# First feed-forward of a two-layer gated block: the grid as integers from ScalarE with the first bias, and VectorE's steps of a pair in another order

### What is the reference?

```python
def float2fix(x, mantissa_bits):        # multiples of 2^-8
    s = jnp.float32(2.0 ** mantissa_bits)
    q = jnp.round(x * s) / s
...
h = jnp.einsum('bsd,df->bsf', x, w1) + b1      # 256 -> 1024
h = float2fix(h, MANT_BITS)
h = pwlin_gelu_basic(h, MANT_BITS, MANT_BITS)  # linear between knots 0.25 apart
h = float2fix(h, MANT_BITS)
out = jnp.einsum('bsf,fd->bsd', h, w2) + b2    # 1024 -> 256
return float2fix(out, MANT_BITS)
```

### What does the change do?

ScalarE now multiplies by 256, adds 256 times the first bias (a per-feature column, hence one instruction for each half) and writes 32-bit integers; the GELU evaluations read these with a scale of 2^-8. TensorE's bias matmuls, the rows and constants they needed (two small loads, three small VectorE steps, one GpSimd step) go. VectorE's loop has its steps in another order.

```diff
             def to_grid(g):
...
-                act.activation(aB[:, g % 2, :, :], H[:, g % 2, :, :], ACT.Identity,
-                               bias=small[:, 18:19]).then_inc(grid_ready, 1)
+                for f in range(2):
+                    col = 2 * (g % PAIRS) + f
+                    ins = act.activation(aB[:, g % 2, f, :].bitcast(I32), H[:, g % 2, f, :], ACT.Identity, scale=256.0,
+                                         bias=b1_grid[:, col:col + 1])
+                ins.then_inc(grid_ready, 1)
...
+                act.activation(b1_grid[:, :], PS[:, 5, 320:328], ACT.Copy, scale=256.0).then_inc(b1_ready, 1)
...
-                    act.activation(g0B[:, g % 2, :, :], kB[:, g % 2, :, :], ACT.Gelu,
+                    knot = kB[:, g % 2, :, :].bitcast(I32)
+                    act.activation(g0B[:, g % 2, :, :], knot, ACT.Gelu, scale=2.0 ** -8).then_inc(gelu_ready, 1)
+                    act.activation(kB[:, g % 2, :, :], knot, ACT.Gelu, scale=2.0 ** -8,
                                    bias=small[:, 16:17]).then_inc(gelu_ready, 1)
-                    act.activation(kB[:, g % 2, :, :], kB[:, g % 2, :, :], ACT.Gelu,
-                                   bias=small[:, 17:18]).then_inc(gelu_ready, 1)
...
             for g in range(NB_PAIRS + LAG):
                 r = NC + g // PAIRS + 1
+                if 1 <= g <= NB_PAIRS:
+                    rises(g - 1)
                 if g < NB_PAIRS:
-                    segment(g)
+                    knots(g)
+                if 1 <= g <= NB_PAIRS:
+                    weigh(g - 1)
+                if g < NB_PAIRS:
+                    offsets(g)
                     if g % PAIRS == PAIRS - 1 and g > PAIRS:
                         ffn_residual(g // PAIRS - 1)
...
                 if 1 <= g <= NB_PAIRS:
-                    interpolate(g - 1)
+                    quantise(g - 1)
                 if 2 <= g <= NB_PAIRS + 1:
                     low_half(g - 2)
...
-                if 1 <= g <= NB_PAIRS:
-                    quantise(g - 1)
...
                 for f in range(2):
-                    if g < NB_PAIRS:
-                        pe.matmul(H[:, g % 2, f, :].rearrange("p (a b) -> p a b", a=4),
-                                  bias_hl, bcast(pick_row[:, 2 * (g % PAIRS) + f, :].unsqueeze(1), [P, 4, P]),
-                                  start=True, stop=False)
```

More of the change, by code:

```diff
@@ L15 @@
 P = 128
-GRID8 = 1.5 * 2.0 ** 15
-GRID0 = 1.5 * 2.0 ** 23
 STEP = 0.25
@@ L99, in flamingo_gated_two_layers @@
         biasT = sb("biasT", [P, NBR])
+        b1_grid = sb("b1_grid", [P, 8])
         ident = sb("ident", [P, P])
@@ L158, in flamingo_gated_two_layers @@
         bias_rows = take(0, P)
-        b1_rows = take(0, P)
         wq1_raw = take(0, KD, D)
@@ L245, in flamingo_gated_two_layers @@
         bq_hl = bq_pad[:, :, 0:KEYS]
-        pick_row = w_hi[:, 5, :, :, :].rearrange("p a b c -> p (a b c)").rearrange("p (r n) -> p r n", n=P)
         minus_ident = w_hi[:, 6, 1, 0, 0:P]
-        bias_hl, bias_hi = w_hi[:, 6, 0, 0, 0:P], w_hi[:, 6, 0, 1, 0:P]
         gD = view(0, 2, 2, 512)
@@ L301, in flamingo_gated_two_layers @@
         par_ready = sem("par_ready")
-        pick_ready = sem("pick_ready")
+        b1_ready = sem("b1_ready")
         vblk_zeroed = sem("vblk_zeroed")
@@ L328, in flamingo_gated_two_layers @@
         shift_ready = sem("shift_ready")
-        bias_split = sem("bias_split")
         knot_ready = sem("knot_ready")
@@ L447, in flamingo_gated_two_layers @@
         block = ctx.enter_context(nc.Block())
-        N_CTX, N_V0, N_LATER = 2, 4, 9
+        N_CTX, N_V0, N_LATER = 2, 4, 7
         PLACES = [(j, h) for j in range(KJ) for h in range(HH) if KEYS * h < min(P * (j + 1), HK) and KEYS * (h + 1) > P * j]
@@ L479, in _ @@
                 later(bias_rows[at_row - 4:at_row - 2, :], rows(src))
-            for row in (0, 32):
-                later(b1_rows[row:row + 8, :], rows(b1_0))
             load_x(3)
@@ L593, in low_parts @@
                     ins.then_inc(w_lo_ready, 1)
-            pool.tensor_tensor(pick_row, bcast(ident[:, 0:8].unsqueeze(2), [P, 8, P]),
-                               bcast(ident[:, 32:40].unsqueeze(2), [P, 8, P]), ALU.add).then_inc(pick_ready, 1)
             power(0)
@@ L833, in _ @@
             act.activation(minus_ident, ident[:, :], ACT.Copy, scale=-1.0).then_inc(minus_ready, 1)
+            act.wait_ge(b1_ready, 1)
             to_grid(0)
@@ L1004, in x_lo @@
                                   ALU.subtract).then_inc(xlo_ready, 1)
[L1007 to L1010, removed]
+            link(dve.memset(small[:, 16:17], STEP))
             dve.wait_ge(consts_made, 7)
@@ L1026, in _ @@
             stats(2)
[L1028 to L1033, removed]
             def split_queries():
@@ L1098, in _ @@
                 if c == 0:
-                    split_first_bias()
                     split_queries()
@@ L1106, in _, with knots @@
             dve.wait_ge(late_split, 3)
-            def segment(g):
-                a, k = aB[:, g % 2, :, :], kB[:, g % 2, :, :]
+            def knots(g):
                 dve.wait_ge(grid_ready, g + 1)
@@ L1115, in segment, with offsets @@
                     dve.wait_ge(quant_ready, g - 1)
-                dve.tensor_scalar(k.bitcast(I32), a.bitcast(I32), -STEP_UNITS, None,
+                dve.tensor_scalar(kB[:, g % 2, :, :].bitcast(I32), aB[:, g % 2, :, :].bitcast(I32), -STEP_UNITS, None,
                                   ALU.bitwise_and).then_inc(knot_ready, 1)
+            def offsets(g):
+                a = aB[:, g % 2, :, :]
                 dve.wait_ge(knot_ready, g + 1)
@@ L1122, in _, with rises @@
             offset_at = [0, 0]
-            def interpolate(g):
+            def rises(g):
                 k = kB[:, g % 2, :, :]
@@ L1128, in interpolate, with weigh @@
                 dve.tensor_tensor(k, k, g0B[:, g % 2, :, :], ALU.subtract).then_inc(rise_ready, 1)
+            def weigh(g):
+                k = kB[:, g % 2, :, :]
                 dve.wait_ge(dve_chain, offset_at[g % 2])
@@ L1185, in _ @@
                         attended(NC - 1)
+                        stats(NC + 2)
+                    if g == 2:
+                        shifts(NC + 2, 2)
                 if 1 <= g <= NB_PAIRS:
-                    interpolate(g - 1)
+                    quantise(g - 1)
                 if 2 <= g <= NB_PAIRS + 1:
                     low_half(g - 2)
[L1190 to L1193, removed]
-                if 1 <= g <= NB_PAIRS:
-                    quantise(g - 1)
-                    if g == 1:
-                        stats(NC + 3)
+                if g == 1:
+                    stats(NC + 3)
                 if g == NB_PAIRS + 2:
@@ L1681, in hidden @@
                     pe.wait_ge(e_gelu, 2 * (g - NB_PAIRS - 1))
-                if g == 0:
-                    pe.wait_ge(bias_split, 1)
-                    pe.wait_ge(pick_ready, 1)
                 for f in range(2):
-                    if g < NB_PAIRS:
-                        pe.matmul(H[:, g % 2, f, :].rearrange("p (a b) -> p a b", a=4),
-                                  bias_hl, bcast(pick_row[:, 2 * (g % PAIRS) + f, :].unsqueeze(1), [P, 4, P]),
-                                  start=True, stop=False)
                     for k in range(KD):
                         w = [a[:, u % RING, 0, k, P * f:P * f + P] for a in (w_hi, w_lo)]
-                        ins = split_mm(H[:, g % 2, f, 0:P * n], w, xT(r, k, P * first, P * n), k == 0 and g >= NB_PAIRS,
+                        ins = split_mm(H[:, g % 2, f, 0:P * n], w, xT(r, k, P * first, P * n), k == 0,
                                        k == KD - 1)
```

### What did one profiled run look like?

The page is one execution under the profiler, slowest core; times in us unless marked ns, Lnnn a source line. Parts: engine busy times, 40 slices in busy tenths (PEclk is TensorE's granted clock), DMA queues, the critical chain, the costliest instruction groups (busy, mean ns, idle before and its releaser), DMA issues.

```text
span 509.3 us, 8629 instructions
## 1 busy us (share of the span) xinstructions
PE 479.0 (94%) x3258; PEld 407.4 (80%) x3258; DVE 383.8 (75%) x771; ACT 258.0 (51%) x396; POOL 147.5 (29%) x123
## 2 busy tenths in 40 slices
PE   6999999999999999999999759999999999999991
PEld 4777789898887777777777528988999998999991
DVE  4799999899998867979778896557667575748441
ACT  2667788776865654555546314344434443444120
POOL 4364100010001202212013127115072827354253
PEclk9999999999999999999999979999999999999997
DMA  6523000000000001210311543035364737372041
GB/s 209 157 83 73 24 2 1 0 1 1 1 2 0 24 19 42 84 54 31 125 42 42 167 134 98 18 72 143 105 137 145 154 105 164 94 168 47 1 42 20
DMA packets 37166, 36.06 MB, mean 71 GB/s; under 512 B 6458, under 2 KB 35974, under 8 KB 36998
## 3 DMA queue, kind: packets, MB, share of 16 engines
q1 hardware_dynamic: 30665, 27.65, 17.6%
q0 software_dynamic: 6144, 7.66, 9.1%
q10 hardware_dynamic: 317, 0.21, 0.1%
HBM read 27.70 MB, written 8.39 MB: 71 GB/s over the span
## 4 chain that ended last, share of the span: by engine, by line
PE 65%; DVE 23%; issue 6%; ACT 3%; DMA 2%; POOL 1%; DVEq 0%; ACTq 0%; POOLq 0%
PE PS L1477 14%; PE PS L1478 14%; PE PS L1479 14%; PE PS L1893 5%; PE PS L1837 4%; PE PS L1750 3%; DVE tmp L1139 3%; DVE tmp L1128 3%; DVE hT_lo L1147 3%; PE PS L1497 3%; PE PS L1902 3%; DVE tmp L1116 1%; DVE xn L995 1%; DVE nmaxC L1170 1%; DVE tmp L1119 1%
## 5 line engine op out<-in xcount | busy, mean ns | idle before, releaser
L1477 PE MATMUL PS<-w_hi,hT_hi 128*128 128x256 f32 x384 | 110.3, 287 | 0.1
L1479 PE MATMUL PS<-w_hi,hT_lo 128*128 128x256 f32 x384 | 108.6, 283 | 0.0
L1478 PE MATMUL PS<-w_lo,hT_hi 128*128 128x256 f32 x384 | 108.6, 283 | 0.0
L939 ACT ACTIVATE tmp<-PS,biasT 128x512 f32<-128x512 f32 (+1 forms) x80 | 43.8, 600 | 111.0 <-PE PS L1479 111.0
L664 POOL DMA_INDIRECT out<-tmp,dst_idx x32 | 55.8, 1744 | 99.5 <-DVE tmp L1433 92.8
L1477 PE MATMUL PS<-xT_hi,w_hi 128*128 128x512 f32 (+1 forms) x224 | 81.1, 362 | 0.4 <-DVE xT_lo L1003 0.4
L1478 PE MATMUL PS<-xT_lo,w_hi 128*128 128x512 f32 (+1 forms) x224 | 80.7, 360 | 0.0
L1479 PE MATMUL PS<-xT_hi,w_lo 128*128 128x512 f32 (+1 forms) x224 | 80.5, 359 | 0.0
L1477 PEld LDWEIGHTS PS<-w_hi,hT_hi 128*128 128x128 f32 x384 | 73.4, 191 | 3.3 <-issue 2.3
L1478 PEld LDWEIGHTS PS<-w_lo,hT_hi 128*128 128x128 f32 x384 | 73.5, 191 | 0.8
L1479 PEld LDWEIGHTS PS<-w_hi,hT_lo 128*128 128x128 f32 x384 | 73.5, 191 | 0.0
(11 more groups left out here) (261 smaller groups left out, 865.8 us busy)
## 6 DMA issues: line engine op xcount, KB each, us to landing
w_raw<-in_L_ffn_w SPq DMA_DIRECT2D x72, 256.0 KB, 3.3
residual<-in_x SPq DMA_DIRECT2D x4, 512.0 KB, 5.5
out<-residual SPq DMA_DIRECT2D x3, 512.0 KB, 4.5
normed_rows<-xn SPq DMA_DIRECT2D x3, 512.0 KB, 2.9
kv<-in_L_ffn_b SPq DMA_DIRECT2D x1, 1024.0 KB, 6.6
tmp<-in_L_xattn_Wq SPq DMA_DIRECT2D x2, 256.0 KB, 5.6
out<-residual SPq DMA_DIRECT2D x2, 256.0 KB, 5.1
normed_rows<-xn SPq DMA_DIRECT2D x2, 256.0 KB, 4.0
```

What stands on the lines that cost most here:

```text
L939: act.activation(gD[:, G % 2, f, 0:P * n], H[:, G % 2, f, 0:P * n], ACT.Gelu, bias=biasT[:, col:col + 1]).then_inc(e_gelu, 1)
L1477: pe.matmul(o, lh, rh, start=start, stop=False, skip_group_check=skip)
L1478: pe.matmul(o, lh, rl, start=False, stop=False, skip_group_check=skip)
L1479: return pe.matmul(o, ll, rh, start=False, stop=stop, skip_group_check=skip)
```

### What were the times without the change?

| | before |
|---|---|
| median of 3 runs | 511.42 us |
| profiled execution's own span | 509.3 us |
| first feed-forward | from about 45 to 158 us |
| busy over the span | TensorE 94%, VectorE 75%, ScalarE 51%, GpSimd 29% |
| ScalarE waiting for a pair's hidden product, 56 to 158 us | 0.2 us |
| ScalarE waiting for a weighted pair, 56 to 158 us | 6.6 us |
| VectorE waiting for the output copy, 56 to 158 us | 2.6 us |

### What was predicted before the run?

The prediction took VectorE to bound the first feed-forward, with TensorE nearly full: 0.50 us a pair, 7.4 us at most over some fifteen pairs, about three quarters arriving, 5.4 us, gave 506.0 us, range 503.0 to 509.0.

### What happened to the run time?

The edit saved 1.9% of the run time.

The kernel after takes 501.86 us (median of 4 runs, 501.61 to 501.92), the kernel before 511.34 us in the same runs: a ratio of 0.9813, 95% interval 0.9801 to 0.9824. That is 9.5 us less, where 5.4 us were forecast, and 1.1 us under the low end of the range. The profiled execution of after has a span of 500.1 us.

What follows compares the result with a forecast made beforehand.

Steps and rivals of the forecast that it cites:

- VectorE sets the pace before the change: First feed-forward, sixteen pairs of hidden blocks, about 45 to 158 us: VectorE sets the pace at 6.27 us a pair.
- Three steps of a pair wait for the step just ahead of them: VectorE's offsets, weighting and knots lose 0.50 us a pair; reordering brings the pair from 6.27 to 5.78 us.
- TensorE alone would hold the gain back: First feed-forward: TensorE, busy 15.00 of 15.00 us, must follow; losing two bias matmuls saves it 0.46 us a pair.
- ScalarE's two half-width grid writes: First feed-forward: ScalarE needs a tenth or two of a microsecond more a pair, mostly hidden, being busy 12.77 of 15.00 us.
- Not all will arrive ... I count on about three quarters, 5.4 us: First feed-forward: of 7.4 us at most, about three quarters arrive, 5.4 us, because of chunk-end waits and a nearly full TensorE.
- 7.4 us at most: First feed-forward: upper limit of the gain from VectorE's shorter pairs, over some fifteen pairs.
- the waits at the chunk ends: At each chunk's end VectorE waits for the output copy behind TensorE; a reason for the discount, not sized separately.
- ScalarE making the Gelu pair late, 514.5 us: First feed-forward: dearer grid writes delay VectorE's rises, 0.2 us on sixteen pairs, giving 514.5 us; chance of slower 0.05.

### Why was the prediction right about the mechanism and too small in its sum?

The kernel went from 511.34 to 501.86 us. The main cause: two engines, VectorE and a few microseconds behind it TensorE, bounded the first feed-forward, and the change relieved both. VectorE's new order, alone, brings the kernel to 507.8 us, where TensorE holds it; taking TensorE's bias matmuls away, alone, leaves it at 511.4 us, where VectorE holds it; together they bring 9.5 us, far more than the sum of the parts.

- **VectorE sets the pace before the change: right.** With the bias matmuls gone and the old order kept, the time did not move (511.4 us), and the chain of waits of the stage is led by VectorE's steps, as it was before.
- **Three steps of a pair wait for the step just ahead of them, and an independent step between them removes that: right, and the size too.** 6.27 us a pair were to become 5.78; the trace has 5.74. The Trainium skill ("VectorE: DVE Perf Modes", section "The DRAIN you can't avoid") says of a chain of copies with a semaphore after each that "the semaphore costs nothing extra here". This case's trace differs for its own steps: one that waits for the result just ahead starts 1.33 us after it and one that waits for an older result 1.13 to 1.14 us, so the measurement decides that distance to the producer counts.
- **TensorE alone would hold the gain back, and losing 0.46 us a pair lets it follow: right.** With the order alone the kernel gained only 3.4 us and the chain of waits was nearly all TensorE's. With 32 matmuls of the same duration put back as load on the kernel after, it took 507.3 us, 5.4 us more.
- **ScalarE's two half-width grid writes cost a tenth or two of a microsecond more a pair, and this hides: right.** A pair's grid write takes 1.24 to 1.27 us instead of 1.09 to 1.12, and in the stage of the kernel after VectorE waits for ScalarE only once, 0.42 us ahead of the first knots step (0.65 before).
- **"Not all will arrive ... I count on about three quarters, 5.4 us": this step failed.** The sum had 7.4 us at most for VectorE's waits for its own results, and took a quarter off for the waits at the chunk ends and for a full TensorE. The first term arrived nearly whole: 7.3 us of VectorE's gain are steps that follow each other sooner. The waits at the chunk ends were not a loss to come but time to be won, which the sum put at nothing: VectorE stood 2.55 us in all before three residual steps, waiting for output copies behind TensorE, and after the change it does not stand there at all. That took both halves of the change: the three waits were 2.6 us with the order alone and 3.0 us with the bias matmuls alone gone. The later place of the residual step has a small part in it: with the step put 1.74 us earlier one wait of 1.64 us came back, and the kernel took 502.7 us, 0.9 us more, of which the trace shows about 0.5 in the stage. A wait of 1.1 us ahead of the last low half went as well, and the stage began 0.7 us earlier (runs with the same setup began it up to 0.9 us apart, so that part need not be the change's). In all VectorE came 11.6 us sooner to the stage's end. A full TensorE, now the bound, did take something off, 2.3 us, and passed on 9.4.
- **ScalarE making the Gelu pair late, 514.5 us: did not occur.** In the stage of the kernel after no rise waited for the Gelu pair. (The 3.2 us on 511.4 would have made 514.6 us.)

What bounds the stage now is TensorE, narrowly. Without the eight matmuls of the second bias, about 3.4 us of TensorE's time by an estimate from its rows, the kernel took 500.9 us, about 0.9 us less, and the chain of waits was VectorE's again. Since that kernel's interval overlaps that of the kernel after, the size is a rough one, but the last output copy, which waited 2.17 us for TensorE, waited 0.96 us and started 1.2 us sooner.

Left open is why the kernel with the old order and no bias matmuls, which started its first knots step 0.3 us earlier than before, was no faster. From there to its last output copy it took 119.18 us against 118.67, and its first residual step waited 0.4 us longer; ahead of that lies the slower stretch of TensorE that the last section shows. No run took that apart.

### What carries over to other kernels?

Where two engines are both nearly full, price each engine's own floor, not only the gain of the one on the chain: a change that lowers both floors is worth about the drop of the higher one down to the new higher one, and each half of it may show nothing alone. Waits of the bounding engine for a slower partner at the ends of chunks are part of what can be won when the partner is relieved as well, so they are no reason for a discount. In an in-order loop over several tiles in flight, put a step of another tile between a step and the one that reads its result.

### What did the runs show of the hardware that was not expected?

Relieving TensorE without relieving VectorE cost TensorE its clock for a moment. In the kernel with the bias matmuls gone and the old order kept, TensorE stood 2.99 us before the transposes at 72.3 us, and the granted clock of the stretch from 72 to 76 us is 0.63 of full speed, between the levels of 1.2 and 2.4 GHz (0.50 and 1.00), so part of it ran at the lower one. Busy time by stretch (stretch and length in us, then busy us and instructions of TensorE, its weight loads, VectorE, ScalarE and GpSimd, then granted clock, DMA share, GB/s):

```profile
68.00:72.00 4.00, 1.33 (x6) 0.75 (x4) 3.76 (x5) 3.83 (x9) 0.00 (x0) 1.00 0.00 0
72.00:76.00 4.00, 3.68 (x21) 3.71 (x22) 4.00 (x6) 3.89 (x6) 0.00 (x0) 0.63 0.01 4
```

Fourteen matmuls of the second product started 0.21 us apart there instead of 0.12, which makes about 1.3 us of TensorE's time, an estimate from their starts in the trace. In the kernel after, TensorE paused at the same place for 1.60 us and kept the full clock.

A busy row of TensorE over 15 us did not tell who was the bound: before, where VectorE was, it showed 15.00 us in one stretch and 13.89 in another, and after, where TensorE is, 15.00. Stretches as long as a chunk did tell: 24.89 to 25.84 of 26.00 us before, 26.00 of 26.00 in each with the order alone.
